# F16 halves for the queries, keys and values, tiles turned one by one, and sums of four steps in the last chunk

### Which function is being tuned?

```python
# layer 0: x = x + conv attention(group norm(x)), 7x7 neighbourhoods, 8 heads (unchanged here)
# layer 1, per image of T = 56*56 = 3136 tokens and 256 channels:
t = _to_tokens(x)
t = t + _L1_attn_ref(_ln_t(t), w_qkv, b_qkv, w_proj, b_proj)
t = t + _L1_ffn_ref(_ln_t(t), router_w, w1, b1, w2, b2)      # 8 experts, the best 2 of each token

def _L1_attn_ref(x, w_qkv, b_qkv, w_proj, b_proj):           # H, HD = 8, 32
    qkv = x @ w_qkv + b_qkv
    q, k, v = jnp.split(qkv, 3, axis=-1)
    # each reshaped to (B, heads, T, 32)
    att = jnp.einsum('bhqd,bhkd->bhqk', q, k) * (1.0 / math.sqrt(HD))
    att = jnp.where(causal[None, None], att, jnp.float32(-jnp.inf))
    att = jax.nn.softmax(att, axis=-1)
    y = jnp.einsum('bhqk,bhkd->bhqd', att, v)
    return y.transpose(0, 2, 1, 3).reshape(Bq, Tq, Cq) @ w_proj + b_proj
```

### Which lines change?

The weights (scaled per kind by a bound) and the normalized tokens are split into F16 high and low parts, and each product of queries, keys or values is the sum of three F16 products: high by high, high by low, low by high. The high part of a tile is a second copy by ACT out of the same bank, the low part a difference on POOL. The weights' high parts are made by ACT in group 5 of the stream, the low parts by DVE in group 6; the values are scaled back as DVE takes them out of PSUM. PE turns a tile after each projected tile and no longer four after four, over three banks and not four, and the last four tiles after one unit and not after four. In the attention there are eight buffers of exponentials and not six, and four of sums and not three; in the last chunk the denominators come from sums of four steps (POOL, DVE, POOL), in all others from pairs on POOL as before. The simulated order of the units is made anew with these rules.

```diff
-STEPS, PAIRS = 6, 3
+STEPS, GROUPS_OF_SUMS = 8, 4
...
+        w_halves = sb("w1_halves", [128, 2, CC, 3 * CH], F16)
+        x_halves = sb("x1_halves", [128, 2, CC, TOK], F16)
...
-            pool.wait_ge(w_in, 64)
-            pool.tensor_tensor(squares[:], w[:, :, 0:2 * CH], w[:, :, 0:2 * CH], ALU.mult).then_inc(squares_done, 1)
+            pool.wait_ge(w_in, 48)
+            pool.tensor_tensor(squares[:], w[:], w[:], ALU.mult).then_inc(squares_done, 1)
+            for i in range(NT):
+                cols = slice(i * PT, (i + 1) * PT)
+                pool.wait_ge(turned_evac, i + 1)
+                pool.tensor_tensor(x_halves[:, 1, :, cols], wide[:, :, cols], x_halves[:, 0, :, cols], ALU.subtract).then_inc(xl_done, 1)
...
-                        act.activation(wide[:, :, i * PT:(i + 1) * PT], ps[4 + i % 4][:, 0:2 * PT].rearrange("p (c t) -> p c t", c=CC),
-                                       ACT.Copy).then_inc(turned_evac, 1)
-                if g == 1:
-
-                    act.wait_ge(longest_done, 1)
+                        turn_bank = ps[4 + i % 3][:, 0:2 * PT].rearrange("p (c t) -> p c t", c=CC)
+                        act.activation(wide[:, :, i * PT:(i + 1) * PT], turn_bank, ACT.Copy)
+                        act.activation(x_halves[:, 0, :, i * PT:(i + 1) * PT], turn_bank, ACT.Copy).then_inc(turned_evac, 1)
...
-                if g == NS - 1:
-                    for kind in range(2):
+                if g == 5:
+                    for kind in range(3):
                         act.wait_ge(chain, 4)
-                        each = w[:, :, kind * CH:(kind + 1) * CH]
-                        act.activation(each, each, ACT.Copy, scale=factors[:, kind:kind + 1]).then_inc(w_up, 1)
+                        act.activation(w_halves[:, 0, :, kind * CH:(kind + 1) * CH], w[:, :, kind * CH:(kind + 1) * CH], ACT.Copy,
+                                       scale=factors[:, kind:kind + 1]).then_inc(w_hi, 1)
...
+                if g == 6:
+                    for kind in range(3):
+                        cols = slice(kind * CH, (kind + 1) * CH)
+                        dve.wait_ge(w_hi, kind + 1)
+                        dve.scalar_tensor_tensor(out=w_halves[:, 1, :, cols], in0=w[:, :, cols], scalar=factors[:, kind:kind + 1],
+                                                 in1=w_halves[:, 0, :, cols], op0=ALU.mult, op1=ALU.subtract).then_inc(w_lo, 1)
...
-                dve.tensor_tensor(values[0:n, m, :], ps[4 + m % 4][0:n, 0:CH], vb_row[0:n, :], ALU.add).then_inc(v_evac, 1)
+                dve.scalar_tensor_tensor(out=values[0:n, m, :], in0=ps[4 + m % 4][0:n, 0:CH], scalar=down_v[0:n, 0:1], in1=vb_row[0:n, :],
+                                         op0=ALU.mult, op1=ALU.add).then_inc(v_evac, 1)
...
+        PRODUCTS = ((0, 0), (0, 1), (1, 0))
...
-                    if i >= 4:
-                        pe.wait_ge(turned_evac, i - 3)
+                    if i >= 3:
+                        pe.wait_ge(turned_evac, i - 2)
                     for c in range(CC):
-                        mm = pe.transpose(ps[4 + i % 4][:, c * PT:(c + 1) * PT], xhat[0:PT, i % (2 * GT), c * 128:(c + 1) * 128], ident[0:PT, 0:PT])
+                        mm = pe.transpose(ps[4 + i % 3][:, c * PT:(c + 1) * PT], xhat[0:PT, i % (2 * GT), c * 128:(c + 1) * 128], ident[0:PT, 0:PT])
                     mm.then_inc(turned, 1)
...
-                    pe.wait_ge(turned_evac, GT * (m + 1))
+                    pe.wait_ge(xl_done, GT * (m + 1))
                 for k in range(CC):
-                    mm = pe.matmul(ps[m % 4][:, 0:SUP], w[:, k, kind * CH + c * 128:kind * CH + (c + 1) * 128],
-                                   wide[:, k, cols], start=(k == 0), stop=(k == CC - 1))
+                    for a, b in PRODUCTS:
+                        mm = pe.matmul(ps[m % 4][:, 0:SUP], w_halves[:, a, k, kind * CH + c * 128:kind * CH + (c + 1) * 128],
+                                       x_halves[:, b, k, cols], start=(k + a + b == 0), stop=(k == CC - 1 and a == 1))
                 mm.then_inc(qk_ready, 1)
...
-            for g in range(NS):
-                project(g)
-                if g == 1:
-
+            def add_squares(kinds):
+
+                n = len(kinds) * CH
+                for k in range(CC):
+                    mm = pe.matmul(norms[:, 0:n], ones[:], squares[:, k, kinds[0] * CH:kinds[0] * CH + n], start=(k == 0), stop=(k == CC - 1))
+                mm.then_inc(norms_ready, 1)
+
+            for i in range(NT):
+                if i == 2 * GT:
                     pe.wait_ge(ones_set, 1)
                     pe.wait_ge(squares_done, 1)
-                    for k in range(CC):
-                        mm = pe.matmul(ps[7][:, 0:2 * CH], ones[:], squares[:, k, :], start=(k == 0), stop=(k == CC - 1))
-                    mm.then_inc(norms_ready, 1)
-                if g > 1:
-                    turn(g - 2)
-            turn(NS - 2)
-            pe.wait_ge(w_up, 2)
-            for m in range(4):
-                multiply(m)
-            turn(NS - 1)
-            for m in range(4, UNITS):
+                    add_squares((0, 1))
+                if i == 3 * GT + 2:
+                    pe.wait_ge(longest_done, 1)
+                    add_squares((2,))
+                project(i)
+                if i >= 2 * GT:
+                    turn(i - 2 * GT)
+            for i in range(NT - 2 * GT, NT - GT):
+                turn(i)
+            pe.wait_ge(w_lo, 3)
+            multiply(0)
+            for i in range(NT - GT, NT):
+                turn(i)
+            for m in range(1, UNITS):
                 multiply(m)
             for i in range(KT):
                 if i >= 4:
                     pe.wait_ge(v_evac, i - 3)
                 n = keys_at(i)
                 for k in range(CC):
-                    mm = pe.matmul(ps[4 + i % 4][0:n, 0:CH], wide[:, k, 128 * i:128 * i + n], w[:, k, 2 * CH:3 * CH],
-                                   start=(k == 0), stop=(k == CC - 1))
+                    for a, b in PRODUCTS:
+                        mm = pe.matmul(ps[4 + i % 4][0:n, 0:CH], x_halves[:, b, k, 128 * i:128 * i + n], w_halves[:, a, k, 2 * CH:3 * CH],
+                                       start=(k + a + b == 0), stop=(k == CC - 1 and a == 1))
                 mm.then_inc(v_ready, 1)
...
-        den += [("den", c, s, j, True) for j in range(0, last, 2)] + [("den", c, s, last, False)]
+
+        many = 4 if s == QS - 1 else 2
+        den += [("den", c, s, j, min(many, last - j)) for j in range(0, last, many)] + [("den", c, s, last, 0)]
...
+    def next_sum():
+
+        best = None
+        for u, j in to_sum:
+            n, w = group_no[u], HC * width(u[2], j)
+            if j == u[3] + 1:
+                if n >= len(sum_free) + GROUPS_OF_SUMS:
+                    continue
+                ready = max(exps[("pv",) + u[1:3] + (j,)])
+                if n >= GROUPS_OF_SUMS:
+                    ready = max(ready, sum_free[n - GROUPS_OF_SUMS])
+                engines = ("POOL",)
+            else:
+                if (u, j - 1) not in sum_end:
+                    continue
+                ready = max(sum_end[(u, j - 1)], max(exps[("pv",) + u[1:3] + (j,)]))
+                engines = ("DVE",) if j == u[3] + 2 else ("POOL",)
+            for engine in engines:
+                time = 160 + 2.14 * w if engine == "POOL" else 70 + 1.1 * w
+                if best is None or ready < best[0]:
+                    best = (ready, engine, time, u, j)
+        return best
...
+        while True:
+            units = list(next_units())
+            best = next_sum()
+            if best is None or best[0] > max(free["PE"], min(ready for ready, _ in units)):
+                break
+            ready, engine, time, u, j = best
+            to_sum.remove((u, j))
+            order.append(("sum",) + u[1:4] + (j, engine))
+            sum_end[(u, j)] = run(engine, time, time, ready + SEM)
+            for k in ((u[3], j) if j == u[3] + 1 else (j,)):
+                summed[("pv",) + u[1:3] + (k,)] = sum_end[(u, j)]
+            if j == u[3] + u[4] - 1:
+                sum_ready[u] = sum_end[(u, j)]
...
-        pairs = sb("pairs", [128, PAIRS, HC, QC])
+        group_sums = sb("group_sums", [128, GROUPS_OF_SUMS, HC, QC])
...
+        def add_up(engine, u):
+            _, c, s, j, k, name = u
+            n, step, w = group_no[(c, s, j)], step_of[(c, s, k)], width(s, j)
+            total = group_sums[:, n % GROUPS_OF_SUMS, :, 0:w]
+            engine.wait_ge(exp_done, exps[step])
+            if k == j + 1:
+                if n >= GROUPS_OF_SUMS:
+                    engine.wait_ge(den_done, number[grouped[n - GROUPS_OF_SUMS]] + 1)
+                first = probs[:, (step - 1) % STEPS, :, 0:w]
+            else:
+                by, count = sum_at[(c, s, j, k - 1)]
+                engine.wait_ge(sum_done[by], count)
+                first = total
```

(132 more changed lines are left out.)

7 lines of the change are left out of this document (4 added, 3 removed).

### What does the profiler show before the change?

One profiled execution on the slowest core, in us unless ns is written; L12 is line 12 of the kernel. 1 busy time (PEld: TensorE's weight loads), 2 busy tenths in 40 slices (PEclk: granted clock), 3 DMA queues, 4 the chain that ended last, 5 costly groups with the idle time before them and its releaser, 6 DMA issues. The chain is left out here.

```text
span 2386.2 us, 69899 instructions
## 1 busy us (share of the span) xinstructions
PE 2208.3 (93%) x30435; PEld 1286.3 (54%) x30435; DVE 1604.5 (67%) x2452; ACT 1188.1 (50%) x2124; POOL 1034.1 (43%) x626
## 2 busy tenths in 40 slices
PE   3999999999999985999999999999983999999999
PEld 1555665555555564555655555555563455555554
DVE  4766659997899354766659997899356555555554
ACT  1010227777778821010327777778823555555554
POOL 1857005777577862757005777577861000000000
PEclk9999999999999996999999999999995999999999
DMA  7000222110100056000222110100057132324230
GB/s 191 1 1 25 86 98 59 40 29 15 35 19 13 8 183 167 2 1 21 94 93 59 40 30 14 35 20 12 8 182 217 55 86 78 109 55 109 66 90 16
DMA packets 140197, 147.07 MB, mean 62 GB/s; under 512 B 45182, under 2 KB 134822, under 8 KB 138374
## 3 DMA queue, kind: packets, MB, share of 16 engines
q1 hardware_dynamic: 133280, 140.77, 20.2%
q10 hardware_dynamic: 6602, 1.74, 0.4%
HBM read 103.05 MB, written 39.23 MB: 60 GB/s over the span
## 5 line engine op out<-in xcount | busy, mean ns | idle before, releaser
L1256 ACT ACTIVATE probs<-banks 128x512 f32<-128x512 f32 (+1 forms) x1300 | 707.4, 580 | 179.9 <-PE banks L1345 115.8
L1210 POOL TENSOR_TENSOR pairs<-probs 128x1024 f32<-128x1024 f32 (+1 forms) x288 | 654.8, 2280 | 254.4 <-ACT probs L1256 208.6
L1268 DVE TENSOR_REDUCE top<-banks 128x3 f32<-128x1536 f32 (+5 forms) x364 | 576.4, 1583 | 112.5 <-PE banks L1315 57.1
L1345 PE MATMUL banks<-q_terms,k_terms 97*32 97x256 f16 (+1 forms) x10384 | 472.3, 268 | 9.1 <-ACT probs L1256 3.2
L1364 PE MATMUL banks<-probs,rows 128*32 128x256 f32 (+2 forms) x5792 | 398.7, 353 | 3.3 <-ACT sums L1241 2.6
L1345 PEld LDWEIGHTS banks<-q_terms,k_terms 97*32 97x32 f16 x10384 | 234.0, 95 | 217.7 <-ACT probs L1256 109.2
L418 POOL TENSOR_TENSOR scores<-biased,nmask 112x1008 f32<-112x1008 f32 x112 | 234.2, 2106 | 166.6 <-DVE biased L514 110.9
L1870 PE MATMUL banks<-xs,w_sb 128*128 128x448 f16 x1344 | 275.2, 355 | 8.0 <-DVE xs L1798 5.3
L1892 PE MATMUL banks<-hid,w_sb 128*128 128x448 f16 x1344 | 272.4, 353 | 0.0
L1269 DVE TENSOR_REDUCE top<-banks 128x1 f32<-128x512 f32 (+5 forms) x364 | 226.4, 622 | 0.0
L1810 DVE SCALAR_TENSOR_TENSOR weighed<-gel,up_h,comb_b 128x896 f32<-128x896 f32 x112 | 129.0, 1152 | 144.5 <-ACT gel L1705 144.2
(11 more groups left out here) (180 smaller groups left out, 2407.2 us busy)
## 6 DMA issues: line engine op xcount, KB each, us to landing
comb_b<-comb_rows SPq DMA_DIRECT2D x14, 1792.0 KB
base<-in_x SPq DMA_DIRECT2D x6, 1568.0 KB, 14.8
q_terms<-parts SPq DMA_DIRECT2D x144, 64.0 KB
rows<-in_x SPq DMA_DIRECT2D x4, 1568.0 KB, 8.6
stream_rows<-tiles SPq DMA_DIRECT2D x14, 448.0 KB, 3.2
tiles_again<-stream_rows SPq DMA_DIRECT2D x14, 448.0 KB, 8.2
normed_t<-turned_sb SPq DMA_DIRECT2D x14, 448.0 KB
resid_t<-turned_sb SPq DMA_DIRECT2D x14, 448.0 KB
```

What stands on the lines that cost most here:

```text
L1210: pool.tensor_tensor(pairs[:, n % PAIRS, :, 0:w], probs[:, step % STEPS, :, 0:w], probs[:, (step + 1) % STEPS, :, 0:w], ALU.add).then_inc( ...
L1256: act.activation(probs[0:keys, step % STEPS, h:h + heads, at:w], scores_at(ps[ST[slot[u] % len(ST)]], s, j, heads), ACT.Exp, scale=rate).t ...
L1268: dve.tensor_reduce(top[0:rows, r % 2, 0:HC - 1, kb], banks[0:rows, TRIO:TRIO + HC - 1, 0:w], AX.X, ALU.max).then_inc(max_done, 1)
L1345: mm = pe.matmul(bank[lane:lane + span, col + at:col + w], k_terms[c][:, h + k, 128 * tile + lane:128 * tile + lane + span], q_terms[:, b, ...
```

### How long did it take before?

| | |
|---|---|
| median of 3 runs | 2387.31 us (2385.31 to 2389.08) |
| the profiled execution | 2388.38 us |
| its span in the trace | 2386.2 us |
| PE busy | 2208.3 us (93%) |
| DVE busy | 1604.5 us (67%) |
| ACT busy | 1188.1 us (50%) |
| POOL busy | 1034.1 us (43%) |

### Did it help?

The edit saved 0.77% of the run time.

| | before | after |
|---|---|---|
| median | 2387.65 us (2385.31 to 2389.08, 4 runs) | 2369.67 us (2369.48 to 2370.71, 4 runs) |
| ratio | | 0.9923, 95% interval 0.9907 to 0.9940 |
| the profiled execution, its span | 2388.38 us, 2386.2 us | 2370.71 us, 2368.9 us |
| DVE, ACT, POOL busy | 1604.5, 1188.1, 1034.1 us | 1629.5, 1202.3, 1070.4 us |

The kernel takes 18.0 us less; 37 were forecast, and the time lies above the forecast range. The page's line of busy time shows PE down by 33.1 us (2208.3 before), nearly twice what the kernel won. So the cheaper products arrived, and something else took time back.

A forecast was written before the change was run, and what follows sets the result against it. PE was taken to bound the projection stage and to be busy nearly all the attention. Gains of 2 x (12.9 + 3 + 1) + 3 = 37 us gave 2350 us, range 2334 to 2366; faster 0.94.

The forecast's parts named there:

- The F16 products: Projection stage, PE-bound: six F16 matmuls cut a query or key unit from 1.69 to 1.23 us, 12.9 us per image.
- the values: Projection stage: value products fall from 0.87 us a tile to perhaps 0.80, winning 2 to 4 us per image.
- The stream of tiles: Ahead of the products: less stall at 268 to 288 us, set against DVE's added splits, counted as 1 us per image.
- the stall at its end: Stream, 268 to 288 us: earlier weight halves and last tiles turned after one unit take 2 to 3 us of it.
- DVE's splits of the weights: Stream, where DVE is 9.76 us busy of ten: three splits at 0.68 us each give 2 us back.
- ACT's doubled evictions: Projection stage: the second eviction of each tile meets an idle engine, with no cost counted.
- the last tiles, turned after one unit: End of the stream: with halves ready earlier, this should take 2 to 3 us of the stall.
- The attention: Last chunk, four times: 48 fewer F32 records at 23 ns, 1.1 us each; 2 to 4 us in all after POOL waits.
- the deeper buffers: Attention: they only meet ACT waits of 1.3 us for POOL in 355 us; no gain counted.
- The way to the slower side: Attention: new issue order costs 4% of about 500 us, 20 us an image, about 2391 us; slower had chance 0.04.

### Why was the prediction right in its direction and wrong in its size and in one of its steps?

The direction was right: faster was forecast and measured. The size was not: 37 us were forecast, 18.0 measured (2387.65 to 2369.67 us). The main cause is the stream of tiles ahead of the products, in which the order of the new work makes VectorE and then TensorE wait: it took 32.2 us back. That as much as 18.0 us was left is in part luck, as the attention gave 9 us more than forecast and the products nearly 6. Point by point:

- **The F16 products.** It was forecast that a unit of queries or keys falls from 1.69 to 1.23 us because PE sets the pace there, 12.9 us per image (the 1.69 us are busy time; the 3.6 us of idle that the forecast took to be counted in it stand beside it), and that the values give 2 to 4 us more. Measured: 1.19 us a unit (168 records in 33.3 us), 15.2 and 12.1 us per image, and 5.1 us for the values. The mechanism was right. The values were sized too low, since the fear that weight loads would hide less well did not come true: 110 ns a record, and 117 was the estimate by columns. F32 needs about four times the time of F16 here: the values' 24 full tiles took 20.9 us for 48 F32 matmuls, 435 ns each, against 110 ns. So three F16 products cost about three quarters of one in F32. The Trainium skill, page "FP8 and Floating Point Precision", section "TensorE Precision Notes", says that true FP32 takes four passes through the array; by that rule, the trace agrees.

- **The stream of tiles: the step that failed, and the main cause of the missing gain.** It was forecast that the stall at its end loses 2 to 3 us, that DVE's splits of the weights give 2 us back, as they add 2 us of busy time to a nearly full engine, and that ACT's doubled evictions meet an idle engine and cost nothing: about 1 us won per image. Measured: the stream from the first projected tile to the first unit went from 42.2 and 43.0 us to 58.7 us in both images, 32.2 us in all. The splits did cost 2.08 us of DVE, but their place cost more. The low parts stand in DVE's order ahead of the additions of group 6 and wait 6.9 us for high parts that ACT makes behind evictions of tiles that PE turns late; the bound stands ahead of group 5 and waits 4.1 us for ACT's root. While DVE waits, projected tiles lie in PSUM untouched, then PE waits (6.8 us at the longest), and the granted clock falls to 0.66 (0.67 in the same place before). The prediction counted durations and never asked where in the order each new operation stood and what it would wait for.

  With DVE's two blocks moved behind the additions, nothing else changed, the kernel took 2357.14 us, 12.5 us less. With the tiles turned four after four and the blocks left ahead, it took 2364.19 us, 5.5 us less. With both it took 2352.08 us, 17.6 us less, and the stream 47.0 and 46.8 us. So the order of the work accounts for 23.6 of the 32.2 us lost in the stream and for 17.6 us of the kernel's time, about as much as the 18.0 us that were won, and DVE's two waits weigh most in it. The other 8.6 us were not taken apart; with both orders put back PE still waited 2.0 us in the first image for ACT's doubled evictions, which the forecast had at nothing.

  The Trainium skill, page "PSUM — Partial Sum Buffer", section "Engine vs sequencer instructions", says that the queues of ScalarE, VectorE and GpSimdE are strictly first in, first out. By that rule a wait blocks all that stands behind it in the queue, and the trace agrees: DVE sat idle for 6.85 us and took up no projected tile.

- **Turning one by one.** The forecast had no term for it; only the last tiles, turned after one unit, were counted as part of a gain. Turning one by one lets PE meet each group of normalized tiles just as it is ready: PE waited 10.4 us for them in the first image against 1.2 before (6.8 of the 10.4 stand behind DVE's own wait), and still 6.0 us once DVE's blocks were moved. Turning four after four brought that to 2.3 us and the kernel from 2357.14 to 2352.08 us.

- **The attention.** It was forecast at 2 to 4 us in all, all of it from the smaller number of denominator products, with the deeper buffers worth nothing since ACT waited only 1.3 us for POOL. Measured: 12.1 us less in the attention's own stretches. Per image PE's busy time fell by 2.6 and 4.1 us and its idle time by 2.5 and 2.9 us:
```profile
344.70:844.70 500.00, 484.78 (x11735) 280.45 (x11735) 396.19 (x440) 379.52 (x728) 344.73 (x171) 0.99 0.12 29
1238.70:1739.10 500.40, 485.43 (x11735) 280.12 (x11735) 396.21 (x440) 379.42 (x728) 344.75 (x171) 0.99 0.12 29
```
  These are the attentions of both images before (window and its length, then PE, PEld, DVE, ACT and POOL busy with their instructions, the granted clock, the DMA share and GB/s), and these after:
```profile
340.50:835.40 494.90, 482.23 (x11639) 278.46 (x11639) 402.69 (x446) 377.53 (x728) 344.98 (x171) 0.99 0.12 30
1228.00:1721.40 493.40, 481.31 (x11638) 277.45 (x11639) 402.69 (x446) 377.64 (x728) 344.98 (x171) 0.99 0.12 30
```
  The 96 records fewer per image are those forecast; at 23 ns they are 2.2 us. By its place, the gain lies at the end: the stretch from the last score wave (the products for the row maxima) to the end of the attention fell from 48.5 to 42.2 us in both images, with 56 exponentials in it in the first image and not 66, while the part ahead of it changed by no more than 1.2 us. The worth of the deeper buffers was put too low: with six in place of eight the changed kernel took 2377.75 us, 8.1 us more, and 66 exponentials and 47.5 us stood at the end again. ACT's waits for a buffer did not show it. A likely reason, not tried by itself, is that the order is simulated ahead, so that the want of a buffer becomes another order and not a wait in the trace. With sums of two steps in the last chunk too, and eight buffers, it took 2376.84 us, 7.2 us more: the last chunk itself was no slower (9.99 us against 9.94), but 69 exponentials and 49.8 us stood at the end. So sums of four also act by what the simulated order puts last, and not by their fewer products alone.

- **The way to the slower side** was that the new order changes more often between score waves and the rest. The lists of units that the two kernels build have 359 such changes each, so the cause of that loss was absent.

The sum as measured between landmarks: 32.2 us lost in the stream, 27.3 won in the units, 10.2 in the values, 12.1 in the attention.

### What carries over to other kernels?

When work is added to an engine that runs its instructions in order, its duration is the smaller question; ask what it waits for, what that waits for in turn, and which hand-over stands behind it. Put set-up work that depends on another engine's queue behind the operations that feed the others: here that move alone was worth 12.5 us of 2370, nearly half of what the cheaper products gave in both images (27.3 us in the units). And where an order is built by a simulation ahead of time, a short wait for a buffer in the trace does not say that more buffers are worthless.

### What did the runs show of the hardware that was not expected?

The same code can run at another granted clock of TensorE from one kernel to the next, and here this was worth 4 to 5 us of a gain. With the new attention alone in the kernel before (2380.24 us), the attention took 11.8 us less and the kernel 6.5 us. In what follows the attention, which is the same code, a stretch in which PE is busy for 20.00 of 20 us ran at a granted clock of 0.87, where the kernel before had 1.00. The 20 us ahead of it had PE busy 17.69 us in both, at 0.96 and 1.00. The changed kernel, with the same new attention, had 1.00 in both, and the changed kernel with tiles turned four after four and DVE's blocks moved had 0.93 and 0.90. So the shorter attention does not bring it by itself, and which earlier work does is not shown.

The attention too begins at a low clock: 5 to 10 us after its first score wave it is 0.50 in both of the kernels that follow. Here are the windows at 15 to 20 us after its first score wave, first the changed kernel, then the one with tiles turned four after four and DVE's blocks moved:
```profile
355.50:360.50 5.00, 4.62 (x127) 2.58 (x129) 4.66 (x7) 3.90 (x8) 1.80 (x1) 1.00 0.33 84
```
```profile
344.00:349.00 5.00, 4.53 (x86) 2.55 (x86) 3.96 (x7) 3.14 (x6) 0.94 (x1) 0.70 0.33 83
```
The clock is at 0.70 of full speed and not 1.00, with 86 records done and not 127. The attention of that kernel took 497.1 and 496.6 us, 2.2 and 3.2 us more than the same program took in the changed kernel. Of the two levels, 1.2 and 2.4 GHz, a window's 0.70 is a mean. The Trainium skill, page "TensorE: Matmul & The Clock Gate", section "Loop structure matters more than you think", says that the loop nest decides whether matmuls stay warm. Here the loop nest of the attention is the same in both kernels and the clock is not, so in these traces the nest alone does not decide it.
